# Value blocks and late output blocks of L2 and L3 multiplied as high and low halves, with all splits one to two steps sooner

## The chip, the cores and the metric

The kernel runs on all 8 cores of one Trainium2 chip, as one program on every core. Each core works on 2 of the 16 batches, that is on 128 rows of 512 columns, and no core talks to another. The metric is the device time of the slowest core in microseconds (us). The kernel before has a median of 328.29 us over 3 runs (328.08 to 328.73).

## The reference

A stream `x` (16 x 64 x 512, float32) goes through four layers, L0 to L3. Each layer is a cross attention on a context `ctx` and a feed-forward part (F0 to F3), each behind a layer norm and added to `x`:

```python
x = x + _L2_xattn_ref(_layernorm(x, axis=-1), ctx_4096, mask_1x1xSxS2_ff0, L2_xattn_Wq, ...)
x = x + _L2_ffn_ref(_layernorm(x, axis=-1), L2_ffn_router_w, L2_ffn_A, L2_ffn_B)
x = x + _L3_xattn_ref(_layernorm(x, axis=-1), ctx_4096, L3_xattn_Wq, L3_xattn_Wk, L3_xattn_Wv, L3_xattn_Wo)

# _L2_xattn_ref: 32 query heads, 8 of keys and values, 128 columns each
q = _rmsnorm((hidden_states @ Wq.T).reshape(...), q_norm_w)
k = _rmsnorm((cross_attention_states @ Wk.T).reshape(...), k_norm_w)
v = (cross_attention_states @ Wv.T).reshape(...)
probs = jax.nn.softmax(q @ k.T * scale + attention_mask, axis=-1)
return (probs @ v) @ Wo.T
```

L3 has the same form without the head norms, with 4 heads of keys and values, and its keys and values come from the context and the stream together (128 instead of 64 of them). All of it is float32.

## The kernel before

**Blocks.** Every weight matrix is cut into blocks of 512 x 512 (1 MB). A list `STREAM` names them in the order of their use: of L1, L2 and L3 each the eight query blocks `q 0` to `q 7`, the eight output blocks `o 0` to `o 7`, and key and value blocks (`L2 v 0`, `L2 v 1` stand after `q 1` and `q 2`). SyncE loads them in this order into a ring of 10 areas; block n waits until block n - 10 was used. A block costs four matmuls (one for each 128 rows of it) of 128 x 512.

**Two ways to multiply.** `stream_raw` (L970) multiplies the loaded float32 block as it is ("native" here): 4 matmuls, each of them two records in the trace. `stream` (L934) multiplies a "split" block: both operands are there as a high half in the type fp32r and a low half (the value less its high half), and the product is 12 matmuls of one record each, high x high, high x low and low x high, without low x low. The function `native` (L99) says which blocks go which way. The high half of the weights is made by ScalarE (`high_w`, L378: two activations of half a block), the low half by VectorE (`low_w`, L645: one subtraction over the block), which is written over the loaded block. Four areas hold high halves; the m-th split block waits for the use of the one four before it.

**Order.** Every engine has its own fixed list of work, in steps i = 0 to 11 for each attention (`attend`: L554 on ScalarE, L835 on VectorE, L1155 on TensorE). Step i of TensorE holds: `output(i-4)` (probabilities x values into `o_banks`), the query block q i with the scores of group i-2 inside it, the transposes of the query rows i-1 (`turn_rows`) and of the probabilities i-3 (`turn_probs`), and the output block o i-4. In L2, steps 1 and 2 have the value blocks v 0 and v 1 before the next query block. In steps 7 to 11 the next `output` and `scores` are put inside the output block (`next_parts`, L1240). A dense block writes one of two banks in turn; `bank_free` (L1001) waits until the block two before it was taken out of its bank, for a query block of L2 by `norm_heads` on VectorE (L703): a sum of the squares that ScalarE made, a root on ScalarE, and a multiplication into `rows`.

**ScalarE in a step:** `copy_o` (o_banks to the left operand of the output block), the split, `copy_queries`, `square_heads`, `copy_probs`, `exp_scores`, `norm_heads`. In steps 0 to 3 of L2 the order is its own (L558 to L573). **VectorE in a step:** `low_w`, `shift_scores` (L840), `take_rows` (L723), `probabilities` (L854); in steps 0 to 3 of L2 the low half comes last.

Which block is split in which step stands in `SPLIT_AT`; before, in L2 and L3 query blocks 4 to 7 are split in steps 2 to 5, and the two context blocks of L3 in steps 8 and 9 of L2.

```python
if block[1] == "q":
    return block[0] == "L0" or block[2] < PLAIN_QUERIES
return block[1] in ("o", "base") or block[2:] == ("x",) or block[0] in ("L0", "L1") or block[:2] == ("L2", "v")
```

Of the kernel before, what the change touches and what calls it, by code (L numbers as in the profile page):

```python
# [13 lines left out]
F32 = mybir.dt.float32  # L14
# [80 lines left out]
PLAIN_QUERIES = 4  # L95


def native(block):

    if block[1] == "q":  # L100
        return block[0] == "L0" or block[2] < PLAIN_QUERIES
    return block[1] in ("o", "base") or block[2:] == ("x",) or block[0] in ("L0", "L1") or block[:2] == ("L2", "v")
# [3 lines left out]

SPLIT_AT = {(lay_, i_): (lay_, "q", i_ + 2) for lay_ in LAYERS for i_ in range(PLAIN_QUERIES - 2, GROUPS - 2)}
SPLIT_AT.update({("L1", 8): ("L2", "k", 0), ("L1", 9): ("L2", "k", 1), ("L2", 8): ("L3", "k", "ctx"), ("L2", 9): ("L3", "v", "ctx")})
# [25 lines left out]
OUTS = GROUP_USES["L1"] + GROUP_USES["L2"] + GROUP_USES["L3"]  # L134
SUMS = ["L0", "F0", "L1", "F1", "L2", "F2", "L3", "F3"]


def build(nc, a, out):
    with ExitStack() as ctx:
# [30 lines left out]
        up = {"F0": sb("up_F0", 2 * D), "F2": sb("up_F2", D), "F3": sb("up_F3", D)}  # L170
# [12 lines left out]
        oT = [sb(f"oT{i}", GH * P)[:, :].rearrange("p (h r) -> p h r", h=GH) for i in range(2)]  # L183
# [40 lines left out]
        o_full, o_copied, wo_done = sem("o_full"), sem("o_copied"), sem("wo_done")  # L224
# [142 lines left out]
        def _(act):  # L367
# [115 lines left out]
            def copy_o(use):  # L483
                n = OUTS.index(use)
                act.wait_ge(o_full, n + 1)
                if n >= 2:
                    act.wait_ge(wo_done, n - 1)
                dst = oT[n % 2].rearrange("p h (b r) -> p b h r", b=BPC)
                nc.scalar.activation(dst, o_by_batch.rearrange("p b (h r) -> p b h r", h=GH), ACT.Copy).then_inc(o_copied, 1)  # L489
# [64 lines left out]
            def attend(lay):  # L554
                scale = 1.0 if lay != "L3" else float(HD) ** -0.5
                width = 4 * S if lay != "L3" else 4 * P
                for i in range(STEPS):
                    if lay == "L2" and i < LAG_O:  # L558
# [27 lines left out]
                    if lay == "L2" and i < GROUPS:  # L586
                        square_heads((lay, "q", i))
# [4 lines left out]
                    if lay == "L2" and i < GROUPS:  # L592
                        norm_heads((lay, "q", i))
# [15 lines left out]
            norm_heads(("L2", "k", 0))  # L609
            turned_keys("L2", 0)  # L610
# [21 lines left out]
        def _(dve):  # L632
# [202 lines left out]
            def attend(lay):  # L835
# [17 lines left out]

                def probabilities(use):  # L854
# [9 lines left out]
                for i in range(STEPS):  # L864
                    lead = i < (LAG_O if lay == "L2" else 2)
                    if not lead and i < GROUPS and not (lay == "L1" and i == LAG_S):
                        for n in split_in(lay, i):
                            low_w(n)
# [20 lines left out]
                    if lay == "L1" and i == LAG_S:  # L889
                        for n in split_in(lay, i):  # L890
                            low_w(n)
# [25 lines left out]
            take_rows(("L2", "k", 1))  # L917
            attend("L2")
# [14 lines left out]
        def _(pe):  # L933
# [221 lines left out]
            def attend(lay):  # L1155
# [3 lines left out]
                for i in range(STEPS):  # L1159
# [25 lines left out]
                    def output(g):  # L1185
# [3 lines left out]
                        if n >= 1:  # L1189
                            pe.wait_ge(o_copied, n)  # L1190
# [35 lines left out]
                    if lay == "L2" and i in VALUE_STEPS:  # L1226
                        dense_ctx((lay, "v", VALUE_STEPS.index(i)))
                    if 0 <= i - LAG_P < GROUPS - 1:
                        turn_probs(i - LAG_P)
                    if 0 <= i - LAG_O:  # L1230
# [6 lines left out]
                        if i == STEPS - 2:  # L1237
# [7 lines left out]
                        if GROUPS - 1 <= i < STEPS - 1:  # L1245
                            ahead[1] = next_parts
                        pe.wait_ge(o_copied, n + 1)
                        stream_raw(sum_bank[:, :], STREAM.index((lay, "o", g)), lambda h: oT[n % 2][:, h, :], g == 0, g == GROUPS - 1,
                                   ahead).then_inc(wo_done, 1)
# [112 lines left out]
```

## Time and profile before

| | value |
|---|---|
| median of 3 runs | 328.29 us |
| the profiled execution, its own time | 328.2 us |
| its span (first to last instruction, slowest core) | 326.1 us |
| spans of the 8 cores | 324.1 to 326.1 us |
| granted TensorE clock | 0.998 to 1.000 of full |
| busy: TensorE, VectorE, ScalarE | 95%, 52%, 35% |
| DMA | 71.89 MB, mean 220 GB/s |
| attention of L2 | from about 136 to 215 us |
| attention of L3 | from about 228 to 313 us |

A row of the timeline has the start in us from the span's start, the time in us, the engine, the line, the operation, the target and sources by name, the shape and how many instructions were merged; in square brackets stands how long the engine had been idle and what released it. PE is TensorE's matmul, PEld its weight load, DVE VectorE, ACT ScalarE. Ends of matmuls are modelled, so the time of a stretch on TensorE is read from start to start. A row of the groups has the busy time in us and the mean of one instruction in ns. A row of a stretch has its bounds and length, then the busy time (instructions) of PE, PEld, DVE, ACT and POOL, the granted clock, the busy share of the DMA engines and GB/s. `w_ring` is a native block, `w_high` and `w_low` are the halves of a split one; `rope_b` in L2 holds the squares.

### The profile page before, as it was taken

Reading aid. Unit: us, or ns where it says so; the run is one execution under the profiler, and the core shown is the slowest. Engines: PE = TensorE matmul, PEld = TensorE weight load, DVE = VectorE, ACT = ScalarE, POOL = GpSimd, SP = SyncE. Lnnn points to the kernel's source line nnn. Section 1 sums busy time; section 2 is a strip of 40 time slices with the busy share of each in tenths; the row PEclk is TensorE's granted clock in tenths of the full one; section 3 lists DMA queues with packets and bytes.
Section 4 is the critical chain, followed back from the end, with each engine's and each line's share of the span. In section 5 each row is a group of like instructions: output and inputs, shape, how many; then the busy total and the mean of one; then the engine's idle time right before and its main releaser. Section 6 shows DMA issues by size and latency. Waiting matters only on the chain.

```text
span 326.1 us, 3832 instructions; the slowest of 8 cores (324.1 to 326.1 us)
## 1 busy us (share of the span) xinstructions
PE 308.8 (95%) x1370; PEld 170.6 (52%) x1370; DVE 168.8 (52%) x303; ACT 115.4 (35%) x237; POOL 9.5 (3%) x15
## 2 busy tenths in 40 slices
PE   2999989989999999999999999998999999999996
PEld 2344544554556445544455665356445766665552
DVE  1205532799957563423797545734128855463121
ACT  3322212545322442443576344412233542223211
POOL 0000100001111001000000000000000000000010
PEclk9999999999999999999999999999999999999999
DMA  7999999999998568988867775707999474000000
GB/s 178 305 336 324 339 323 334 330 318 327 334 304 237 163 235 264 283 267 257 252 218 245 237 243 183 240 17 169 315 316 337 163 237 151 0 1 2 0 0 32
DMA packets 11966, 71.89 MB, mean 220 GB/s; under 512 B 1462, under 2 KB 2358, under 8 KB 3756
## 3 DMA queue, kind: packets, MB, share of 16 engines
q1 hardware_dynamic: 11792, 71.57, 69.4%
q8 instruction: 11, 0.18, 0.2%
q10 hardware_dynamic: 156, 0.08, 0.1%
q14 instruction: 7, 0.06, 0.1%
HBM read 71.38 MB, written 0.26 MB: 220 GB/s over the span
## 4 chain that ended last, share of the span: by engine, by line
PE 86%; DVE 4%; issue 4%; ACT 3%; DMA 1%; DVEq 0%; ACTq 0%
PE bank L977 49%; PE bank L1045 5%; PE o_banks L1195 5%; PE bank L952 5%; PE bank L959 5%; PE bank L946 4%; PE bank L1171 3%; PE bank L1181 2%; PE bank L1205 2%; DMA identity<-in_ident 1%; PE bank L1108 1%; ACT w_high L376 1%; PE bank L1101 1%; PE bank L1029 1%; PE bank L1057 1%
## 5 line engine op out<-in xcount | busy, mean ns | idle before, releaser
L977 PE MATMUL bank<-w_ring,oT 128*128 128x512 f32 x200 | 93.0, 599 | 0.2
L977 PE MATMUL bank<-w_ring,l_rows 128*128 128x512 f32 x136 | 63.1, 601 | 1.6 <-ACT l_rows L424 1.6
L977 PEld LDWEIGHTS bank<-w_ring,oT 128*128 128x128 f32 x200 | 35.4, 190 | 34.9 <-issue 32.8
L649 DVE TENSOR_TENSOR w_low<-w_ring,w_high 128x2048 fp32r<-128x2048 f32 x16 | 36.6, 2290 | 10.8 <-ACT w_high L376 10.6
L428 ACT ACTIVATE qT<-bank 128x512 f32<-128x512 f32 x25 | 14.9, 597 | 72.3 <-PE bank L1045 72.2
L977 PEld LDWEIGHTS bank<-w_ring,l_rows 128*128 128x128 f32 x136 | 24.1, 190 | 26.7 <-issue 24.8
L376 ACT ACTIVATE w_high<-w_ring 128x1024 fp32r<-128x1024 f32 x32 | 31.9, 1048 | 0.0
L489 ACT ACTIVATE oT<-o_banks 128x512 f32<-128x512 f32 x24 | 14.3, 594 | 26.5 <-PE o_banks L1195 26.3
L977 PE MATMUL bank<-w_ring,cT 128*128 128x512 f32 x48 | 22.1, 592 | 0.0
L1045 PEld LDWEIGHTS bank<-identity,rows 128*128 128x128 f32 x128 | 15.8, 141 | 12.0 <-issue 9.0
L1195 PE MATMUL o_banks<-pT,v 64*128 64x256 f32 (+1 forms) x96 | 19.7, 414 | 2.4 <-ACT pT L481 2.4
L672 DVE TENSOR_TENSOR x<-bank,x 128x512 f32<-128x512 f32 x8 | 5.5, 691 | 29.6 <-PE bank L977 19.0
L1195 PEld LDWEIGHTS o_banks<-pT,v 64*128 64x128 f32 (+1 forms) x96 | 10.7, 186 | 17.7 <-issue 11.2
L1045 PE MATMUL bank<-identity,rows 128*128 128x128 f32 x128 | 19.3, 273 | 0.4 <-DVE rows L701 0.4
L856 DVE TENSOR_REDUCE small<-s_sb 128x4 f32<-128x256 f32 (+1 forms) x24 | 12.2, 508 | 14.0 <-ACT s_sb L470 12.4
L392 ACT ACTIVATE small<-small 128x1 f32<-128x1 f32 (+1 forms) x21 | 6.2, 296 | 37.2 <-DVE small L659 32.8
L470 ACT ACTIVATE s_sb<-s_sb 128x256 f32<-128x256 f32 (+1 forms) x24 | 11.7, 489 | 18.4 <-DVE s_sb L852 18.4
L952 PE MATMUL bank<-w_high,xT_lo 128*128 128x512 f32 x48 | 15.5, 414 | 0.0
L708 DVE TENSOR_REDUCE small<-rope_b 128x4 f32<-128x512 f32 x10 | 6.8, 684 | 16.7 <-ACT rope_b L464 16.7
L481 ACT ACTIVATE pT<-bank 128x256 f32<-128x256 f32 (+3 forms) x28 | 12.1, 430 | 8.9 <-PE bank L1205 5.7
L959 PE MATMUL bank<-w_high,xT_hi 128*128 128x512 f32 x48 | 14.7, 428 | 0.0
L862 DVE TENSOR_TENSOR probs<-s_sb,small 128x256 f32<-128x256 f32 (+1 forms) x24 | 13.6, 569 | 0.8
(140 smaller groups left out, 324.8 us busy)
## 6 DMA issues: line engine op xcount, KB each, us to landing
w_ring<-in_w SPq DMA_DIRECT2D x64, 1024.0 KB, 7.8
packed<-in_packed SPq DMA_DIRECT2D x1, 512.0 KB, 25.5
up_F<-in_upF SPq DMA_DIRECT2D x2, 256.0 KB, 18.5
bias_F<-in_biasF SPq DMA_DIRECT2D x2, 256.0 KB, 20.9
gate_w<-in_gF SPq DMA_DIRECT2D x1, 504.0 KB, 20.0
up_F<-in_upF SPq DMA_DIRECT2D x1, 448.0 KB, 23.6
x<-in_x SPq DMA_DIRECT2D x1, 256.0 KB, 3.6
l_rows<-in_ctx SPq DMA_DIRECT2D x1, 256.0 KB, 4.4
```

Source lines behind the costliest of these rows:

```text
L376: nc.scalar.activation(high_area(n)[:, half], ring[n % RING][:, half], ACT.Copy).then_inc(w_hi, 1)
L428: nc.scalar.activation(dst, src, ACT.Copy, scale=scale).then_inc(turn_free, 1)
L489: nc.scalar.activation(dst, o_by_batch.rearrange("p b (h r) -> p b h r", h=GH), ACT.Copy).then_inc(o_copied, 1)
L649: nc.vector.tensor_tensor(low_area(n), ring[n % RING][:, :], high_area(n).bitcast(F32), ALU.subtract).then_inc(w_lo, 1)
L856: chain(nc.vector.tensor_reduce(sm, sv, AX_X, ALU.add))
L862: nc.vector.tensor_tensor(dst, sv, rc.unsqueeze(2).to_broadcast([P, 4, w]), ALU.mult).then_inc(p_ready, 1)
L946: yield nc.tensor.matmul(dst, lhs(c)[0], wlo[:, c, :], start=False, stop=last and not low and c == KC - 1)
L952: yield nc.tensor.matmul(dst, lhs(c)[1], whi[:, c, :], start=False, stop=last and bool(low) and c == KC - 1)
L959: nc.tensor.matmul(dst, lhs(c)[0], whi[:, c, :], start=first and c == 0, stop=False)
L977: ins = nc.tensor.matmul(dst, lhs(c), w[:, c, :], start=first and c == 0, stop=last and c == KC - 1)
L1045: ins = nc.tensor.transpose(dst, part, ident)
L1195: ins_ = nc.tensor.matmul(o_by_batch[:, b, :], of_b, p_[keys, b * 256:(b + 1) * 256] if wide else p_[keys, 0:256], start=True, stop=True)
```

## The change

Three things. L2's value blocks v 0 and v 1, L2's output blocks o 4, o 5, o 6 and L3's output blocks o 4 to o 7 are no longer native: nine blocks, each with two activations for its high half, one subtraction for its low half, and 12 fp32r matmuls in place of 4 float32 ones. The left operand of such an output block has halves too: `copy_o` writes `oT_hi`, and a new `low_o` on VectorE subtracts it from `o_banks` into `oT_lo`; the next `output` waits for this instead of for the copy. All splits of L2 and L3 go to other steps: q 4 to q 7 in steps 0 to 3, o 4 to o 6 in steps 4 to 6, L3's o 7 in step 8, v 0 in step 10 of L1, v 1 during the norms before L2. And the order of ScalarE and VectorE from step 4 on is new in L2 and L3: ScalarE does `exp_scores` before `copy_queries` and `copy_probs`, and the split last; VectorE takes the low half of the step before first; the last `turn_probs` of an attention stands before o 6 instead of inside it. The loads and the number of areas are unchanged, and all of L0, L1 up to step 9, and the feed-forward parts stay.

```diff
+SPLIT_OUTPUTS = {"L1": (), "L2": (4, 5, 6), "L3": (4, 5, 6, 7)}
...
-    return block[1] in ("o", "base") or block[2:] == ("x",) or block[0] in ("L0", "L1") or block[:2] == ("L2", "v")
+    if block[1] == "o":
+        return block[2] not in SPLIT_OUTPUTS[block[0]]
+    return block[1] == "base" or block[2:] == ("x",) or block[0] in ("L0", "L1")
...
-SPLIT_AT = {(lay_, i_): (lay_, "q", i_ + 2) for lay_ in LAYERS for i_ in range(PLAIN_QUERIES - 2, GROUPS - 2)}
-SPLIT_AT.update({("L1", 8): ("L2", "k", 0), ("L1", 9): ("L2", "k", 1), ("L2", 8): ("L3", "k", "ctx"), ("L2", 9): ("L3", "v", "ctx")})
+SPLIT_AT = {("L1", i_): ("L1", "q", i_ + 2) for i_ in range(PLAIN_QUERIES - 2, GROUPS - 2)}
+SPLIT_AT.update({(lay_, i_): (lay_, "q", i_ + PLAIN_QUERIES) for lay_ in ("L2", "L3") for i_ in range(GROUPS - PLAIN_QUERIES)})
+SPLIT_AT.update({(lay_, g_): (lay_, "o", g_) for lay_ in ("L2", "L3") for g_ in (4, 5, 6)})
+SPLIT_AT.update({("L1", 8): ("L2", "k", 0), ("L1", 9): ("L2", "k", 1), ("L1", 10): ("L2", "v", 0), ("L2", 8): ("L3", "k", "ctx"), ("L2", 9): ("L3", "v", "ctx")})
+SPLIT_AT["L3", 8] = ("L3", "o", 7)
...
-                dst = oT[n % 2].rearrange("p h (b r) -> p b h r", b=BPC)
+                dst = (oT_hi if use in SPLIT_OUTS else oT)[n % 2].rearrange("p h (b r) -> p b h r", b=BPC)
...
                         norm_heads((lay, "q", i))
+                        for n in split_in(lay, i):
+                            high_w(n)
                         if i in VALUE_STEPS:
                             values(lay, VALUE_STEPS.index(i))
+                        continue
+                    if lay != "L1" and LAG_O <= i < GROUPS:
+                        copy_o((lay, i - LAG_O))
+                        if lay == "L2":
+                            square_heads((lay, "q", i))
+                        exp_scores((lay, i - LAG_S), width, scale)
+                        copy_queries((lay, i - LAG_Q))
+                        copy_probs((lay, i - LAG_P), width)
+                        if lay == "L2":
+                            norm_heads((lay, "q", i))
+                        if i == GROUPS - 1:
+                            copy_o((lay, i + 1 - LAG_O))
                         for n in split_in(lay, i):
                             high_w(n)
+                        continue
+                    if lay != "L1" and i >= GROUPS:
+                        if i == GROUPS:
+                            copy_queries((lay, i - LAG_Q))
+                        if i < STEPS - 1:
+                            copy_probs((lay, i - LAG_P), width)
+                        if i == GROUPS:
+                            exp_scores((lay, i - LAG_S), width, scale)
+                        if i < STEPS - 1:
+                            copy_o((lay, i + 1 - LAG_O))
+                        if i == GROUPS:
+                            for n in split_in(lay, i):
+                                high_w(n)
+                            exp_scores((lay, i + 1 - LAG_S), width, scale)
+                        if lay == "L2" and i in (GROUPS + 1, GROUPS + 2):
+                            high_half(at("L3", "v", "ctx"), i - GROUPS - 1)
...
             norm_heads(("L2", "k", 0))
+            high_w(at("L2", "v", 1))
...
+                def low_o(use):
+
+                    n = OUTS.index(use)
+                    dve.wait_ge(o_copied, n + 1)
+                    hi, lo = [o[n % 2].rearrange("p h (b r) -> p b h r", b=BPC) for o in (oT_hi, oT_lo)]
+                    nc.vector.tensor_tensor(lo, o_by_batch.rearrange("p b (h r) -> p b h r", h=GH), hi.bitcast(F32), ALU.subtract).then_inc(o_lo, 1)
...
-                    if not lead and i < GROUPS and not (lay == "L1" and i == LAG_S):
+                    if lay != "L1" and LAG_O <= i:
+                        if LAG_O < i < GROUPS:
+                            for n in split_in(lay, i - 1):
+                                low_w(n)
+                        if i <= GROUPS:
+                            shift_scores((lay, i - LAG_S))
+                            if i < GROUPS:
+                                take_rows((lay, "q", i))
+                            probabilities((lay, i - LAG_S))
+                        if i + 1 - LAG_O in SPLIT_OUTPUTS[lay]:
+                            low_o((lay, i + 1 - LAG_O))
+                        if i == GROUPS:
+                            shift_scores((lay, i + 1 - LAG_S))
+                            probabilities((lay, i + 1 - LAG_S))
+                        if i > GROUPS:
+                            for n in split_in(lay, i - 1):
+                                low_w(n)
+                        continue
+                    if lay == "L1" and not lead and i < GROUPS and not (lay == "L1" and i == LAG_S):
...
             take_rows(("L2", "k", 1))
+            low_w(at("L2", "v", 1))
...
                         if n >= 1:
-                            pe.wait_ge(o_copied, n)
+                            last = OUTS[n - 1]
+                            pe.wait_ge(*((o_lo, nth(SPLIT_OUTS, last)) if last in SPLIT_OUTS else (o_copied, n)))
...
-                        dense_ctx((lay, "v", VALUE_STEPS.index(i)))
-                    if 0 <= i - LAG_P < GROUPS - 1:
+                        dense((lay, "v", VALUE_STEPS.index(i)), ctx_rows)
+                    if 0 <= i - LAG_P < (GROUPS - 1 if lay == "L1" else GROUPS):
                         turn_probs(i - LAG_P)
...
+                        if (lay, g) in SPLIT_OUTS:
+                            o_hi_ready = lambda c: c == 0 and pe.wait_ge(o_copied, n + 1)
+                            o_lo_ready = lambda c: c == 0 and pe.wait_ge(o_lo, nth(SPLIT_OUTS, (lay, g)))
+                            stream(sum_bank[:, :], at(lay, "o", g), lambda h: [o[n % 2][:, h, :] for o in (oT_hi, oT_lo)], g == 0, g == GROUPS - 1,
+                                   o_hi_ready, o_lo_ready, ahead).then_inc(wo_done, 1)
+                        else:
```

## Rows read from the trace of the kernel before

**Rows 1.** The page's first line and its table of busy time.

```profile
span 326.1 us, 3832 instructions; the slowest of 8 cores (324.1 to 326.1 us)
PE 308.8 (95%) x1370; PEld 170.6 (52%) x1370; DVE 168.8 (52%) x303; ACT 115.4 (35%) x237; POOL 9.5 (3%) x15
```

**Rows 2.** Groups of instructions, whole span: the low half and the high half.

```profile
L649 DVE TENSOR_TENSOR w_low<-w_ring,w_high 128x2048 fp32r<-128x2048 f32 x16 | 36.6, 2290 | 10.8 <-ACT w_high L376 10.6
...
L376 ACT ACTIVATE w_high<-w_ring 128x1024 fp32r<-128x1024 f32 x32 | 31.9, 1048 | 0.0
```

**Rows 3.** Timeline of TensorE before L2's attention: split key block, native query block q 1.

```profile
132.16 1.17 PE L959 MATMUL bank<-w_high,cT_hi 128*128 128x512 f32 x4
...
134.99 0.60 PE L1045 MATMUL bank<-identity,xn 128*128 128x128 f32 x4
...
139.88 3.60 PE L977 MATMUL bank<-w_ring,l_rows 128*128 128x512 f32 x8
143.32 0.60 PE L1045 MATMUL bank<-identity,rows 128*128 128x128 f32 x4
```

**Rows 4.** Timeline of TensorE, step 5 of L2: output, split q 5 with scores inside.

```profile
170.16 0.70 PE L1195 MATMUL o_banks<-pT,v 64*128 64x256 f32 x4
...
170.80 1.19 PE L959 MATMUL bank<-w_high,xT_hi 128*128 128x512 f32 x4
...
172.16 0.69 PE L1181 MATMUL bank<-kT,qT 128*64 128x64 f32 x16
...
172.77 0.97 PE L952 MATMUL bank<-w_high,xT_lo 128*128 128x512 f32 x3
...
174.50 0.60 PE L1045 MATMUL bank<-identity,rows 128*128 128x128 f32 x4
```

**Rows 5.** Timeline, steps 0 to 3 of L2: norms of the query rows, bank waits.

```profile
137.97 0.69 DVE L710 TENSOR_TENSOR rows<-bank,small 128x512 f32<-128x512 f32 x1 [0.60 <-ACT small L393]
...
140.37 0.69 DVE L708 TENSOR_REDUCE small<-rope_b 128x4 f32<-128x512 f32 x1 [1.71 <-ACT rope_b L464]
...
141.42 0.21 ACT L393 ACTIVATE small<-small 128x4 f32<-128x4 f32 x1
...
145.23 0.69 DVE L708 TENSOR_REDUCE small<-rope_b 128x4 f32<-128x512 f32 x1 [2.88 <-ACT rope_b L464]
...
146.52 0.69 DVE L710 TENSOR_TENSOR rows<-bank,small 128x512 f32<-128x512 f32 x1 [0.60 <-ACT small L393]
147.32 0.30 PEld L977 LDWEIGHTS bank<-w_ring,l_rows 128*128 128x128 f32 x2 [0.80 <-DVEq L713]
...
155.67 0.30 PEld L977 LDWEIGHTS bank<-w_ring,l_rows 128*128 128x128 f32 x2 [0.79 <-DVEq L713]
```

**Rows 6.** Busy time by stretch: step 5 of L2; L3 from o 4 to o 7.

```profile
170.16:178.69 8.53, 8.53 (x48) 5.08 (x47) 7.13 (x13) 4.89 (x10) 0.00 (x0) 1.00 0.75 245
294.54:313.07 18.53, 18.53 (x71) 9.84 (x70) 4.49 (x8) 4.93 (x9) 0.00 (x0) 1.00 0.00 1
```

**Rows 7.** Timeline of steps 8 to 10 of L2.

```profile
197.73 1.88 PE L977 MATMUL bank<-w_ring,oT 128*128 128x512 f32 x4
...
202.61 0.38 PE L1205 MATMUL bank<-identity,probs 128*128 128x128 f32 x2
...
202.81 2.29 DVE L649 TENSOR_TENSOR w_low<-w_ring,w_high 128x2048 fp32r<-128x2048 f32 x1 [2.74 <-ACT w_high L376]
202.83 1.88 PE L977 MATMUL bank<-w_ring,oT 128*128 128x512 f32 x4
...
207.34 0.30 PEld L977 LDWEIGHTS bank<-w_ring,oT 128*128 128x128 f32 x2 [0.91 <-ACT oT L489]
...
210.13 2.41 PE L977 MATMUL bank<-w_ring,oT 128*128 128x512 f32 x5
```

**Rows 8.** Timeline of TensorE, steps 9 and 10 of L3.

```profile
303.08 2.74 PE L977 MATMUL bank<-w_ring,oT 128*128 128x512 f32 x6
305.66 0.60 PE L1205 MATMUL bank<-identity,probs 128*128 128x128 f32 x4
```

More of the change, by code:

```diff
@@ L134 @@
 OUTS = GROUP_USES["L1"] + GROUP_USES["L2"] + GROUP_USES["L3"]
+SPLIT_OUTS = [u_ for u_ in OUTS if u_[1] in SPLIT_OUTPUTS[u_[0]]]
 SUMS = ["L0", "F0", "L1", "F1", "L2", "F2", "L3", "F3"]
@@ L169, in build @@
         m1, m2 = sb("m1", 4 * S), sb("m2", 4 * S)
-        up = {"F0": sb("up_F0", 2 * D), "F2": sb("up_F2", D), "F3": sb("up_F3", D)}
+        with nc.sbuf_tensor("up_F0", [P, 2 * D], F32) as up_f0:
+            up = {"F0": up_f0}
+        oT_lo = [sb(f"oT_lo{i}", GH * P, F32R)[:, :].rearrange("p (h r) -> p h r", h=GH) for i in range(2)]
+        up.update({"F2": sb("up_F2", D), "F3": sb("up_F3", D)})
         cores = sb("cores", P)
@@ L182, in build @@
         xT32 = probs[0][:, :].rearrange("p (c r) -> p c r", c=KC)
-        oT = [sb(f"oT{i}", GH * P)[:, :].rearrange("p (h r) -> p h r", h=GH) for i in range(2)]
+        oT, oT_hi = [], []
+        for i in range(2):
+            with nc.sbuf_tensor(f"oT{i}", [P, GH * P], F32) as whole_output:
+                oT.append(whole_output[:, :].rearrange("p (h r) -> p h r", h=GH))
+            oT_hi.append(sb(f"oT_hi{i}", GH * P, F32R)[:, :].rearrange("p (h r) -> p h r", h=GH))
         hm = sb("hm", 2 * P)
@@ L223, in build @@
         p_ready, pt_full, pt_ready = sem("probs_ready"), sem("pt_full"), sem("pt_ready")
-        o_full, o_copied, wo_done = sem("o_full"), sem("o_copied"), sem("wo_done")
+        o_full, o_copied, o_lo, wo_done = sem("o_full"), sem("o_copied"), sem("o_lo"), sem("wo_done")
         squared, act_step, eps_ready = sem("squared"), sem("act_step"), sem("eps_ready")
@@ L585, in attend @@
                         copy_queries((lay, i - LAG_Q))
-                    if lay == "L2" and i < GROUPS:
-                        square_heads((lay, "q", i))
                     if 0 <= i - LAG_P < GROUPS:
@@ L591, in attend @@
                         exp_scores((lay, i - LAG_S), width, scale)
-                    if lay == "L2" and i < GROUPS:
-                        norm_heads((lay, "q", i))
                     if GROUPS - 1 <= i < STEPS - 1:
@@ L888, in attend @@
                         probabilities((lay, i - LAG_S))
-                    if lay == "L1" and i == LAG_S:
+                    if lay == "L1" and i == LAG_S or wide and LAG_S <= i < LAG_O:
                         for n in split_in(lay, i):
@@ L1236, in attend @@
                         ahead = {}
-                        if i == STEPS - 2:
+                        if lay == "L1" and i == STEPS - 2:
                             ahead[0] = lambda: turn_probs(g + 1)
@@ L1246, in attend @@
                             ahead[1] = next_parts
-                        pe.wait_ge(o_copied, n + 1)
-                        stream_raw(sum_bank[:, :], STREAM.index((lay, "o", g)), lambda h: oT[n % 2][:, h, :], g == 0, g == GROUPS - 1,
-                                   ahead).then_inc(wo_done, 1)
+                        if (lay, g) in SPLIT_OUTS:
[4 more added lines that the diff above has]
+                        else:
+                            pe.wait_ge(o_copied, n + 1)
+                            stream_raw(sum_bank[:, :], at(lay, "o", g), lambda h: oT[n % 2][:, h, :], g == 0, g == GROUPS - 1,
+                                       ahead).then_inc(wo_done, 1)
             attend("L1")
```

## The prediction, made before the changed kernel was built or run

> **What bounds the kernel now.** I read the page first: TensorE is busy for 308.8 of 326.1 us and VectorE for half of it [rows 1], so what counts is the length of TensorE's own list and the few places where it waits. Then the timeline of TensorE from start to start, since ends are modelled. A native block without anything inside lasts 143.32 - 139.88 = 3.44 us, 0.43 a record; a split block 134.99 - 132.16 = 2.83 us [rows 3]. With scores inside (172.77 - 172.16 = 0.61) a split block lasts 174.50 - 170.80 - 0.61 = 3.09 us [rows 4]: an interruption costs it 0.26. Third, the places where TensorE is not the bound. Before q 2 and q 3 of L2 the weight load stands idle for 0.80 and 0.79, and what ends it is VectorE giving back a bank (L713) [rows 5]. In step 10 of L2 the load of o 6 waits 0.91 for the copy of its left operand, which had stood behind an exponential, a shift of scores and, at the head, a low half of 2.29 us [rows 7]. Last, the busy time of step 5 of L2: 7.13 of 8.53 us on VectorE [rows 6], so the middle steps are TensorE's, but with little to spare for a list in fixed order.
>
> **Output blocks of L2.** From 197.73 to 202.61, less an output of 170.80 - 170.16 = 0.64 and scores of 0.61 [rows 4], o 4 takes 3.63 us [rows 7]. o 5 and o 6 go from 202.83 to 210.13 and four more records, 1.72 [rows 3], so to 211.85: 9.02 us, less two outputs (1.28) and one transpose pair (202.83 - 202.61 = 0.22) [rows 7], 7.52 for both. After, each has one interruption, 3.09. Gain 0.54 + (7.52 - 6.18 = 1.34) = 1.88 us. In this the stall of step 10 is taken to go: the exponential of group 7 now comes with step 8, and the low half that stood before it comes after. That part of 1.34 above 2 x (3.44 - 3.09) = 0.70, 0.64 us, is the stall and is lost from the gain if another wait takes its place.
>
> **Output blocks of L3.** Six records in two blocks with a transpose behind them take 305.66 - 303.08 = 2.58 = 6 x 0.43 [rows 8], so an interruption costs a native block nothing here, and the four blocks hold 4 x 3.44 = 13.76 of the 18.53 us [rows 6]. After: three with an interruption and o 7 without one, 3 x 3.09 + 2.83 = 12.10. Gain 1.66 us. The last transposes stand ahead of o 6 instead of inside it: the same instructions.
>
> **A rule of the skill on this price.** The Trainium skill, FP8 and Floating Point Precision, TensorE Precision Notes, has true float32 take four passes. By passes a native block is 16 and a split one 12, which would make 3.44 into 2.58 and the seven output blocks worth 7 x 0.86 = 6.0 us, an estimate from that page; the rows agree in direction and show a split block at 2.83 to 3.09.
>
> **Value blocks: nothing.** v 0 and v 1 stand between a query block and one that needs its bank. From q 1 to q 2 the release on VectorE comes at 146.52 + 0.69 = 147.21, q 2 starts at 147.32; at q 3 the same wait again [rows 5]. A value block shorter by 3.44 - 2.83 = 0.61 [rows 3] makes this wait longer, and q 2 and q 3 start no sooner. I take 0 for both; if the release came sooner it would be 1.2 in all.
>
> **Their splits, and q 4's, on VectorE.** The low half of v 1 follows the rows of k 1, done at 137.97 + 0.69 = 138.66, and takes 2.29 [rows 2, 5]: to 140.95, where the sum of q 0's squares started at 140.37. So the norm of q 0 comes 0.6 later; q 0's root ended on ScalarE at 141.63 [rows 5] and now ends at 142.2. Behind it stand the two activations of q 4's high half, 2.0 us together (1.05 each [rows 2], the second starting a little before the first ends): 144.2. Only then can the low half of q 4 run, 2.29: to 146.5. It stands ahead of q 1's sum of squares, which started at 145.23. That is 1.2 late, less about 0.1 since VectorE starts an instruction before the recorded end of the last: 1.1. From this sum to q 2 are 147.32 - 145.23 = 2.09 us of chain without slack [rows 5], so q 2 starts 1.1 later. **Loss 1.1 us**, bounds 0 (the low half gone before the sum) and 2.3 (all of it). The next steps have the same list as before with another block's split, so the loss is carried on and neither grows nor is made good. The Trainium skill, TensorE: Matmul & The Clock Gate, on the array's architectural detail, calls the queues of VectorE and ScalarE strict first in, first out; that speaks against a split put early, and the wait at 207.34 [rows 7] agrees with it.
>
> **Middle steps.** From step 4 the exponential stands ahead of the copies of the queries and the probabilities. In step 4 of L2 the chain low half of q 7, shift, exponential, two copies ends about where the output needs it; I take 0.1, bounds 0 and 0.8. From step 5 the ring is: high half 2.0, low half 2.3 [rows 2], and then shift, exponential, two copies and a root. These are worth at most VectorE's other work in such a step, 7.13 - 2.29 = 4.84 [rows 2, 6], and I take 3.4, since the norm of the query rows and the probabilities lie outside the ring: 7.7, at most 9.1, against a step of 8.53 [rows 6]. Hidden; its cover is TensorE's step, 0.8 us of it.
>
> **The new subtraction.** low_o has no row. Nearest is the multiplication that reads a bank of 512 columns, 0.69 [rows 5]; the far end is the low half of a block with four times the elements, 2.29 [rows 2]. I take 0.69. It is hidden: from the end of an output to the next one TensorE has half a block (1.5), a transpose and half a block, 3.2 us, against a copy and a subtraction of at most 0.69 each, 1.4. VectorE is busy for 4.49 of 18.53 in L3 there [rows 6]. **L3's head:** low halves in steps 0 and 1 delay rows there as well, but three native blocks of 3.44 [rows 3] stand in the way of each need and no bank wait shows; I take 0, bounds 0 and 1.1 as in L2. **L1's end and loads:** the split of v 0 fits into the last output block (low half 2.29 within 3.44); 0. Loads are the same ones; a split waits for one only if it lands later than it did, 0.
>
> **Sum.** 1.88 + 1.66 - 1.1 - 0.1 = 2.34 us less. The profiled execution took 328.2 with a span of 326.1 [rows 1], 2.1 around it, unchanged: 325.9. The median, 328.29, stands 0.1 above it; I say 325.9. About 0.66 us, 0.2%, is what a measurement of this kernel can tell from no change.
>
> **Rivals.** (a) The head is free: VectorE's order costs nothing and the values count. Then 2.34 + 1.1 + 1.2 = 4.6 less, 323.6. For it: VectorE is idle for 2.88 before the sum of q 1's squares [rows 5]. Against: the high half is not there until 144.2. 0.14. (b) The ring of the middle steps is the bound: at 9.1, its far end, it costs 0.6 in each of three steps of L2 and the 0.8 of step 4 comes with it, 2.5 in all, which gives 328.3, no change. 0.08. (c) **Slower:** low_o takes the place of the stall. Each next output waits for it, seven times; all of it exposed costs 7 x 0.69 = 4.8, 330.8. It decides the sign from 0.33 exposed in each (2.34 / 7). Against: 1.8 of slack by the sum above. 0.06. (d) The clock falls. TensorE now stands 1.7 us before q 2, and the longest waits in these steps were 0.8 at a granted clock of 1.00 [rows 5, 6]. At 1.2 instead of 2.4 GHz each us of work takes two, so it decides the sign if 2.3 us of work run so; with twice that, 330.5. The Trainium skill's page on TensorE, in its part on the clock gate, says that an idle array falls to half clock. 0.04. (e) Blocks not split in time, so that the change does nothing of what it says: the loads have been 10 ahead; in (b)'s chance.
>
> **How the numbers follow.** Forecast 0.68. Its own range is 324.8 to 326.8: the head between 0 and 2.3, the stall of 0.64 kept or gone, a split block at 2.83 or 3.09, not all at one end. For 8 in 10 I reach towards (a) and (b): 324.0 to 327.3. Faster by over 0.2% (below 327.6): the forecast, (a) and a part of (b), 0.84; within 0.2%: 0.08; slower: (c), (d) less their mild ends, 0.08.
>
> **What would show it.** Right: records of w_high and w_low in place of native ones, 3.0 to 3.1 for o 4, o 5, o 6 of L2 without what is inside; a weight load before q 2 of L2 idle for over 1.5 us with VectorE as releaser; q 2 about 1.1 later than before counted from q 1; no wait longer than 0.3 before o 6; step 5 of L2 still 8.5. Wrong: a step 5 to 7 of L2 over 8.7, a weight load of an output waiting for low_o, a wait of over 0.3 in steps 1 to 4 of L3, or a granted clock below 0.99. The step I trust least is the head of L2.

## The result, and the profile after

The changed kernel runs at 0.9955 of the kernel before (95% interval 0.9937 to 0.9973), which on 328.4 us is 326.9: 1.5 us less. Measured a second time, together with the experiments, it came to 0.9915 (0.9886 to 0.9945), 2.8 us less. Forecast were 2.3. Some executions of every kernel, with one die or both at a lower clock throughout (0.91 in most of them), are slower as a whole, and the ratios and the counts of cores in this document leave them out.

Behind that small number lie a larger gain and a loss that only some cores have. The cores of the profiled run show it, each with its span and granted clock:

```profile
core 0: 324.4 us, clock 0.998
core 1: 322.1 us, clock 1.000
core 2: 320.1 us, clock 0.999
core 3: 321.4 us, clock 0.999
...
core 7: 323.2 us, clock 0.994
```

The kernel before had 324.1 to 326.1 and no core under 0.998. Core 7 is the one with a lower clock. Core 0 is the longest for another reason: its first matmuls waited 8.8 us for the identity matrix to land. Such a late start differs from run to run and from core to core, and the time is that of the slowest core, so I measure a stage between two fixed points on TensorE: from the transposes of `x` before L2's attention to those before F2, which hold all of L2, and from those before L3's attention to those behind it. A third length, from F0's transposes to the store of the result, is the body of the kernel. Inside a kernel these lengths agree within 0.1 us on all eight cores, unless the clock falls:

| stage | before | after, clock full | after, core 7 |
|---|---|---|---|
| L2 (with its attention) | 83.5 | 82.4 | 83.9 |
| L3 (with its attention) | 88.6 | 86.0 | 85.9 |
| body (from F0's transposes to the store) | 287.4 | 283.7 | 285.2 |

So seven cores gained 3.7 us in the body and core 7 gained 2.2.

The page's first line and busy time, against [rows 1], and the two groups of halves, against [rows 2] (core 0):

```profile
span 324.4 us, 3947 instructions; the slowest of 8 cores (320.1 to 324.4 us)
...
PE 301.6 (93%) x1406; PEld 177.1 (55%) x1406; DVE 193.2 (60%) x319; ACT 131.6 (41%) x255; POOL 9.5 (3%) x15
...
L690 DVE TENSOR_TENSOR w_low<-w_ring,w_high 128x2048 fp32r<-128x2048 f32 x25 | 57.1, 2288 | 11.5 <-ACT w_high L390 11.3
L390 ACT ACTIVATE w_high<-w_ring 128x1024 fp32r<-128x1024 f32 x50 | 49.7, 1048 | 0.0
```

Nine more blocks are split, at the durations of before. TensorE is busy 7.2 us less, and VectorE 24.4 more. The new instructions alone are 9 x 2.29 and the new subtraction, 7 times 0.69, together 25.4; the rows do not say where the other 1.0 went:

```profile
L900 DVE TENSOR_TENSOR oT_lo<-o_banks,oT_hi 128x512 fp32r<-128x512 f32 x7 | 4.8, 690 | 5.2 <-ACT oT_hi L503 5.2
```

**The head of L2**, the timeline of core 0 from the low half of v 1 to the start of q 2, against [rows 5]:

```profile
140.57 2.29 DVE L690 TENSOR_TENSOR w_low<-w_ring,w_high 128x2048 fp32r<-128x2048 f32 x1
...
142.78 0.68 DVE L749 TENSOR_REDUCE small<-rope_b 128x4 f32<-128x512 f32 x1
...
143.94 1.99 ACT L390 ACTIVATE w_high<-w_ring 128x1024 fp32r<-128x1024 f32 x2
...
145.08 0.60 PE L1112 MATMUL bank<-identity,rows 128*128 128x128 f32 x4
...
145.96 2.29 DVE L690 TENSOR_TENSOR w_low<-w_ring,w_high 128x2048 fp32r<-128x2048 f32 x1 [1.21 <-ACT w_high L390]
...
147.35 1.07 PE L1013 MATMUL bank<-w_low,cT_hi 128*128 128x512 f32 x4
148.17 0.68 DVE L749 TENSOR_REDUCE small<-rope_b 128x4 f32<-128x512 f32 x1
...
149.45 0.69 DVE L751 TENSOR_TENSOR rows<-bank,small 128x512 f32<-128x512 f32 x1 [0.60 <-ACT small L407]
150.25 0.30 PEld L1044 LDWEIGHTS bank<-w_ring,l_rows 128*128 128x128 f32 x2 [2.26 <-DVEq L754]
150.25 1.12 PE L1044 MATMUL bank<-w_ring,l_rows 128*128 128x512 f32 x2 [1.84 <-DVEq L754]
```

The low half of v 1 holds up q 0's sum of squares, q 4's high half comes behind the root, q 4's low half behind that, and q 1's sum (148.17) behind it. From the transposes at 145.08 to q 2 are 5.17 us; before they were 147.32 - 143.32 = 4.00 [rows 3, 5]. The loss is 1.17. TensorE, done with v 0 early, stands idle for 1.84 us.

**The clock behind it.** Core 7 in stretches (length, busy time of PE, PEld, DVE, ACT, POOL, granted clock, DMA):

```profile
144.00:148.40 4.40, 2.60 (x11) 1.57 (x9) 3.65 (x4) 2.38 (x5) 0.00 (x0) 1.00 0.90 251
148.40:151.80 3.40, 3.40 (x20) 1.78 (x19) 1.38 (x5) 0.90 (x2) 0.00 (x0) 0.50 0.89 272
151.80:156.00 4.20, 4.20 (x18) 2.70 (x17) 2.59 (x2) 1.39 (x3) 0.00 (x0) 1.00 0.13 21
```

Its q 2 started at 147.76, after the same wait. From 148.4 the granted clock is 0.50, that is 1.2 GHz, for 3.4 us, and then full again. Such a fall is called a dip from here on. It costs the core 83.9 - 82.4 = 1.5 us, and 1.6 on the two dipped cores of the next run: about half of the 3.4, as TensorE is busy all through.

**Steps 8 to 10 of L2**, against [rows 7] (core 0):

```profile
200.62 1.18 PE L1026 MATMUL bank<-w_high,oT_hi 128*128 128x512 f32 x4
...
202.19 0.70 PE L1263 MATMUL o_banks<-pT,v 64*128 64x256 f32 x4
202.83 0.69 PE L1248 MATMUL bank<-kT,qT 128*64 128x64 f32 x16
...
204.95 0.38 PE L1273 MATMUL bank<-identity,probs 128*128 128x128 f32 x2
205.09 1.18 PE L1026 MATMUL bank<-w_high,oT_hi 128*128 128x512 f32 x4
...
212.64 3.59 PE L1044 MATMUL bank<-w_ring,oT 128*128 128x512 f32 x8
```

From o 4 to o 7 are 212.64 - 200.62 = 12.02 us; before it was 211.85 - 197.73 = 14.12. Gain 2.10. o 4 takes 4.33 with an output (0.64) and scores (0.61): 3.08. The three blocks went from 3.63 + 7.52 = 11.15 to 9.23, that is 1.92; the rest of the 2.10 is in the two pairs of transposes, which take 205.09 - 204.95 = 0.14 and 0.13 where they took 0.22. The load of o 6 no longer waits.

**Steps 8 to 11 of L3**, against [rows 6, 8] (core 0; L1175 is the filler behind o 7):

```profile
295.13 1.18 PE L1026 MATMUL bank<-w_high,oT_hi 128*128 128x512 f32 x4
...
300.09 0.60 PE L1273 MATMUL bank<-identity,probs 128*128 128x128 f32 x4
300.45 1.18 PE L1026 MATMUL bank<-w_high,oT_hi 128*128 128x512 f32 x4
...
301.93 1.02 PE L1263 MATMUL o_banks<-pT,v 128*128 128x256 f32 x4
302.61 0.82 PE L1013 MATMUL bank<-w_low,oT_hi 128*128 128x512 f32 x2
...
308.30 1.10 PE L1026 MATMUL bank<-w_high,oT_hi 128*128 128x512 f32 x4
...
311.10 2.89 PE L1175 MATMUL bank<-cT_hi 128*128 128x512 f32 x12
```

311.10 - 295.13 = 15.97 us against 18.53 [rows 6]: 2.56 less, where I had forecast 1.66. Both stretches hold scores of 1.02; the three outputs take 2.77 before and 2.32 after, the two sets of transposes 0.88 and 0.71. What is left are the blocks themselves, which went from 13.86 to 11.92 (forecast: 13.76 to 12.10). The rest is in their neighbours: the output between two parts of o 5 takes 302.61 - 301.93 = 0.68 from start to start, and a set of four transposes 300.45 - 300.09 = 0.36. The same sets in the kernel with native output blocks (experiment 6) take 0.86 and 0.43.

### The profile page after: what moved, and what is told of

It is laid out like the page before. It is cut to its first block, busy times and chain, and to the rows that moved or that the text cites. A ratio compares the mean times of both kernels' runs of the same rounds, so it can differ in the third digit from the quotient of the medians.

```text
span 324.4 us, 3947 instructions; the slowest of 8 cores (320.1 to 324.4 us)
## 1 busy us (share of the span) xinstructions
PE 301.6 (93%) x1406; PEld 177.1 (55%) x1406; DVE 193.2 (60%) x319; ACT 131.6 (41%) x255; POOL 9.5 (3%) x15
## 4 chain that ended last, share of the span: by engine, by line
PE 82%; DVE 6%; ACT 4%; issue 4%; DMA 2%; DVEq 0%; ACTq 0%
PE bank L1044 39%; PE bank L1019 7%; PE bank L1026 7%; PE bank L1013 7%; PE o_banks L1263 5%; PE bank L1112 5%; PE bank L1238 3%; PE bank L1248 2%; DMA identity<-in_ident 2%; PE bank L1273 2%; DVE w_low L690 1%; PE bank L1175 1%; ACT w_high L390 1%; PE bank L1168 1%; PE bank L1096 1%
## 5 line engine op out<-in xcount | busy, mean ns | idle before, releaser
L1044 PE MATMUL bank<-w_ring,oT 128*128 128x512 f32 x144 | 66.5, 598 | 0.1
L690 DVE TENSOR_TENSOR w_low<-w_ring,w_high 128x2048 fp32r<-128x2048 f32 x25 | 57.1, 2288 | 11.5 <-ACT w_high L390 11.3
L390 ACT ACTIVATE w_high<-w_ring 128x1024 fp32r<-128x1024 f32 x50 | 49.7, 1048 | 0.0
L1044 PEld LDWEIGHTS bank<-w_ring,oT 128*128 128x128 f32 x144 | 25.6, 190 | 25.5 <-issue 24.3
L503 ACT ACTIVATE oT<-o_banks 128x512 f32<-128x512 f32 x17 | 10.1, 594 | 14.6 <-PE o_banks L1263 14.6
L1044 PE MATMUL bank<-w_ring,cT 128*128 128x512 f32 x32 | 14.9, 592 | 0.0
L1013 PE MATMUL bank<-w_low,xT_hi 128*128 128x512 f32 x48 | 13.9, 400 | 0.0
```

What stands on the lines that cost most here:

```text
L390: nc.scalar.activation(high_area(n)[:, half], ring[n % RING][:, half], ACT.Copy).then_inc(w_hi, 1)
L690: nc.vector.tensor_tensor(low_area(n), ring[n % RING][:, :], high_area(n).bitcast(F32), ALU.subtract).then_inc(w_lo, 1)
L1013: yield nc.tensor.matmul(dst, lhs(c)[0], wlo[:, c, :], start=False, stop=last and not low and c == KC - 1)
L1044: ins = nc.tensor.matmul(dst, lhs(c), w[:, c, :], start=first and c == 0, stop=last and c == KC - 1)
```

## The experiments

**1. The changed kernel again**, beside the next three.

> The changed kernel once more, as the measure for the others. My theory of what it does: seven split output blocks give 4.7 us, the low half of q 4 costs 1.2 at the head of L2, and on some cores TensorE, which stands about 2 us before q 2, is granted half clock for 3.4 us just behind it, which costs these cores 1.6 more. So cores without the dip should span about 321.5 us and those with it about 323.5, and the time, which is that of the slowest core, about 326.9. The rival, that the dips come from anywhere (chance, the longer fp32r stretches), has them at other places of the trace or on the kernel before as well.

Ratio 0.9915 (0.9886 to 0.9945), by it 325.6 us, less than the 326.9 expected; the spans came as expected. Together with the first measurement 23 of 80 cores had a granted clock of 0.992 to 0.995, at least one of every eight; their spans have a median of 323.5, the others' 321.3 to 321.5. In the traces of this kernel, the first and this one, three cores dipped, all for 3.4 us, and all of them right behind the start of q 2 (13.5 us from the transposes before L2): 148.4 with those transposes at 134.3, 147.9 with 133.9, 149.3 with 135.4. The kernel before has no such core among 144. So the rival, that the dips come from anywhere, falls.

**2. Only q 4's low half moved.**

```diff
                     if i == 1:
                         low_x({"L1": 2, "L2": 4, "L3": 6}[lay])
+                    if lay == "L2" and i == 1:
+                        low_w(at("L2", "q", 4))
...
-                        for n in split_in(lay, i):
+                        for n in split_in(lay, i) if i else []:
                             low_w(n)
```

> Only the low half of q 4 on VectorE is moved behind q 1's rows. Theory (VectorE's fixed order costs the head 1.2, and the wait it makes brings the half clock): q 2 starts 1.2 sooner, the wait before it falls from 2.0 to 0.8, no core dips, and the slowest core gains 1.2 + 1.6: 324.0. Rival 1 (the order costs 1.2 but the dips have nothing to do with the wait): 325.7. Rival 2 (the low half was hidden, the release waits for something else): no change, 326.9.

L2 81.3 instead of 82.4 on all eight cores, no dip among 40 cores, spans with a median of 320.2. The ratio, 0.9895 (0.9846 to 0.9945), has a wide interval; the stage length, the same on all cores, carries the verdict. The timeline shows q 1's sum no longer behind the low half:

```profile
145.32 0.69 DVE L749 TENSOR_REDUCE small<-rope_b 128x4 f32<-128x512 f32 x1 [2.27 <-ACT rope_b L478]
...
146.61 0.69 DVE L751 TENSOR_TENSOR rows<-bank,small 128x512 f32<-128x512 f32 x1 [0.60 <-ACT small L407]
...
147.41 1.13 PE L1046 MATMUL bank<-w_ring,l_rows 128*128 128x512 f32 x2 [0.68 <-DVEq L754]
148.05 2.29 DVE L690 TENSOR_TENSOR w_low<-w_ring,w_high 128x2048 fp32r<-128x2048 f32 x1
```

So the 1.1 us of the head are this one instruction's place, and rival 2 falls. The wait is 0.68 now. Rival 1 (dips unrelated to the wait) falls with the next run.

**3. The wait filled.** The schedule of the changed kernel with eight filler matmuls whose result nobody reads.

```diff
                         dense((lay, "v", VALUE_STEPS.index(i)), ctx_rows)
+                        if i == 1:
+                            keep_clock(8)
```

> The changed kernel with 8 matmuls of 128 x 512 into the idle scores bank between v 0 and q 2, 1.7 us by the rows of the same filler before F2. They take the wait away and nothing of the work: q 2 starts when it did. Theory (idleness brings the half clock): no core below 0.998, cores at 321.5, time 325.2. Rival (the dips have another cause): the same share of dipped cores and 326.9, or a little more for the filler.

L2 82.4 on all cores, exactly the length without a dip, and none of 88 cores under 0.998. Ratio 0.9894 (0.986 to 0.9929), an interval that overlaps that of the changed kernel; the stage and the clock carry the verdict. The fillers end where q 2 starts (core 2):

```profile
143.94 1.07 PE L1013 MATMUL bank<-w_low,cT_hi 128*128 128x512 f32 x4
144.85 1.98 PE L1175 MATMUL bank<-cT_hi 128*128 128x512 f32 x8
146.82 1.13 PE L1044 MATMUL bank<-w_ring,l_rows 128*128 128x512 f32 x2
```

Work that does nothing takes 1.6 us from the cores that would have dipped. So it is the idleness of TensorE before q 2 that brings the half clock. The Trainium skill, TensorE: Matmul & The Clock Gate, Part 1, says that the chip gates the array's clock to half by how busy it has been; these runs agree: 0.50 behind a wait of 1.8 us on some cores, 1.00 with the wait filled.

**4. The value blocks native again.**

```diff
-    return block[1] == "base" or block[2:] == ("x",) or block[0] in ("L0", "L1")
+    return block[1] == "base" or block[2:] == ("x",) or block[0] in ("L0", "L1") or block[:2] == ("L2", "v")
...
-SPLIT_AT.update({("L1", 8): ("L2", "k", 0), ("L1", 9): ("L2", "k", 1), ("L1", 10): ("L2", "v", 0), ...})
+SPLIT_AT.update({("L1", 8): ("L2", "k", 0), ("L1", 9): ("L2", "k", 1), ...})
...
-            high_w(at("L2", "v", 1))
...
-            low_w(at("L2", "v", 1))
...
-                        dense((lay, "v", VALUE_STEPS.index(i)), ctx_rows)
+                        dense_ctx((lay, "v", VALUE_STEPS.index(i)))
```

> The changed kernel with v 0 and v 1 native again, no split of them anywhere. Theory (values give nothing, their splits cost a little): the low half of v 1 no longer delays q 0's norm, so q 4's low half ends 0.5 sooner and q 2 starts 0.5 sooner; TensorE waits only about 0.8 before q 2, so no dip: cores 321.0, time 324.6. Rival (the value blocks give their 0.6 each): 1.2 more than the changed kernel on undipped cores, 322.7, time 325.5 or more.

L2 81.8, 0.6 less than with the halves, no dip among 40 cores, ratio 0.9863 (0.9823 to 0.9902). TensorE waits 0.49 before q 2. By the stage and the missing dips (the interval touches that of the changed kernel), undoing a part of the change makes it faster: in this place the value blocks' halves cost 0.6 us, and on some cores 1.6 more by the idleness that they leave.

**5. The value blocks alone**, on the kernel before.

```diff
-    return block[1] in ("o", "base") or block[2:] == ("x",) or block[0] in ("L0", "L1") or block[:2] == ("L2", "v")
+    return block[1] in ("o", "base") or block[2:] == ("x",) or block[0] in ("L0", "L1")
...
-SPLIT_AT.update({("L1", 8): ("L2", "k", 0), ("L1", 9): ("L2", "k", 1), ("L2", 8): ...})
+SPLIT_AT.update({("L1", 8): ("L2", "k", 0), ("L1", 9): ("L2", "k", 1), ("L1", 10): ("L2", "v", 0), ("L2", 8): ...})
...
             norm_heads(("L2", "k", 0))
+            high_w(at("L2", "v", 1))
...
             take_rows(("L2", "k", 1))
+            low_w(at("L2", "v", 1))
...
-                        dense_ctx((lay, "v", VALUE_STEPS.index(i)))
+                        dense((lay, "v", VALUE_STEPS.index(i)), ctx_rows)
```

> The kernel before with one part of the change alone: v 0 and v 1 as halves, v 0 split in step 10 of L1 and v 1 during the norms. Theory (q 2 and q 3 start when VectorE gives the bank back, whatever stands between): L2's attention as long as before, 83.5 us, TensorE waits 0.6 to 0.7 before each of the two, no core under 0.998 since the waits stay below 1, ratio 1.000. Rival (a shorter block is worth its 0.61 each): 1.2 less, 0.996.

L2 83.4 to 83.5 and the body 287.4: the kernel before to a tenth. Ratio 1.0017 (0.9959 to 1.0075), in itself too wide to tell 0 from 1.2 us; the stage lengths tell it. Where they went, before q 2 and before q 3:

```profile
147.49 1.12 PE L979 MATMUL bank<-w_ring,l_rows 128*128 128x512 f32 x2 [0.63 <-DVEq L714]
...
155.84 1.12 PE L979 MATMUL bank<-w_ring,l_rows 128*128 128x512 f32 x2 [0.64 <-DVEq L714]
```

Two blocks shorter by 0.6 and two waits of 0.63 and 0.64. No dip among 40 cores with waits of this length.

**6. The output blocks native again**, all else as in the change.

```diff
-SPLIT_OUTPUTS = {"L1": (), "L2": (4, 5, 6), "L3": (4, 5, 6, 7)}
+SPLIT_OUTPUTS = {"L1": (), "L2": (), "L3": ()}
...
-SPLIT_AT.update({(lay_, g_): (lay_, "o", g_) for lay_ in ("L2", "L3") for g_ in (4, 5, 6)})
...
-SPLIT_AT["L3", 8] = ("L3", "o", 7)
```

> The changed kernel with all seven output blocks native again, the splits of q 4 to q 7, the value blocks and the new order as in the change. Theory (outputs give 2.1 in L2, the stall before o 6 among it, and 2.6 in L3; the head loses 1.2 and a third of the cores dip): undipped cores 0.3 slower to 0.6 faster than before, since the new order alone takes the 0.6 stall, 325.0 us; dipped ones 326.8, the slowest core 329 and the ratio 1.002. Rival (the new order gives nothing without the halves): ratio 1.004.

L2 84.3, L3 88.5. 19 of 48 cores dipped, and on the three of them that the trace holds L2 is 85.8 to 85.9. Ratio 1.0071 (1.002 to 1.0122): without the output blocks the change is slower than the kernel before. My ratio of 1.002 was too low, since the new order brings only 1.17 - (84.3 - 83.5) = 0.4 of the loss back, not more than it. The stretch from o 4 to o 7 of L2 shows the same: it goes from 197.59 to 209.62 and four more records, 1.72, so to 211.34, 13.75 us against 14.12. The stall before o 6 was therefore worth 0.37, not the 0.64 of the prediction; most of the other 0.27 is what interruptions cost native blocks in L2, 0.20 for o 5 and 0.10 for o 6. The halves of the output blocks are worth 84.3 - 82.4 = 1.9 in L2 and 88.5 - 86.0 = 2.5 in L3. The neighbours of a native block (core 0):

```profile
301.70 1.03 PE L1261 MATMUL o_banks<-pT,v 128*128 128x256 f32 x4
302.56 1.88 PE L1042 MATMUL bank<-w_ring,oT 128*128 128x512 f32 x4
304.28 0.60 PE L1271 MATMUL bank<-identity,probs 128*128 128x128 f32 x4
304.71 1.88 PE L1042 MATMUL bank<-w_ring,oT 128*128 128x512 f32 x4
```

The output lasts 0.86 and the transposes 0.43 until the next native block, against 0.68 and 0.36 until a part of a split one.

**7. The new subtraction done twice.**

```diff
-                    nc.vector.tensor_tensor(lo, o_by_batch.rearrange("p b (h r) -> p b h r", h=GH), hi.bitcast(F32), ALU.subtract).then_inc(o_lo, 1)
+                    chain(nc.vector.tensor_tensor(lo, o_by_batch.rearrange("p b (h r) -> p b h r", h=GH), hi.bitcast(F32), ALU.subtract))
+                    nc.vector.tensor_tensor(lo, o_by_batch.rearrange("p b (h r) -> p b h r", h=GH), hi.bitcast(F32), ALU.subtract).then_inc(o_lo, 1)
```

> The changed kernel with low_o's subtraction done twice, 0.7 more on VectorE for each of the seven outputs, ahead of the release of o_banks. Theory (1.8 us of cover): the seven cost nothing or up to 0.3 in all, undipped cores 321.5, L3's attention 86.0. Rival (low_o stands on the path): 7 x 0.7 = 4.9 more, 326.4.

L2 82.7 to 82.8 and L3 86.4: 0.35 and 0.4 more, 0.8 of 4.9 us, where up to 0.3 was expected. Some 84% of it is hidden, and the cover is thinner than the 1.8 us that I had counted. No output waits for low_o itself. What is late is the shift of the scores, which stands behind low_o in VectorE's list: the exponential waits for it, and the copy of the probabilities, behind the exponential in ScalarE's list, is what the output in step 9 waits for:

```profile
210.35 0.42 ACT L484 ACTIVATE s_sb<-s_sb 128x256 f32<-128x256 f32 x1 [0.83 <-DVE s_sb L893]
210.67 0.37 ACT L495 ACTIVATE pT<-bank 128x256 f32<-128x256 f32 x1
...
211.09 0.70 PE L1264 MATMUL o_banks<-pT,v 64*128 64x256 f32 x4 [0.28 <-ACT pT L495]
```

Its ratio (0.9993, 0.9909 to 1.0078) says nothing by itself.

**8. A version that shortens the chain.** Steps 0 to 3 of L2 in another order on ScalarE and VectorE, and in the later steps of L2 VectorE's low halves behind the scores instead of ahead of them.

```diff
                     if lay == "L2" and i < LAG_O:
-                        if i >= LAG_Q:
-                            copy_queries((lay, i - LAG_Q))
...
                         square_heads((lay, "q", i))
                         if i == 0:
                             turned_keys(lay, 1)
-                        if i >= LAG_S:
-                            exp_scores((lay, i - LAG_S), width, scale)
+                        if i >= LAG_Q:
+                            copy_queries((lay, i - LAG_Q))
+                        if i >= LAG_P:
+                            copy_probs((lay, i - LAG_P), width)
                         norm_heads((lay, "q", i))
-                        for n in split_in(lay, i):
-                            high_w(n)
+                        if i >= LAG_S:
+                            exp_scores((lay, i - LAG_S), width, scale)
+                        if i == 1:
+                            high_w(at(lay, "q", 4))
                         if i in VALUE_STEPS:
                             values(lay, VALUE_STEPS.index(i))
+                        if i:
+                            high_w(at(lay, "q", 4 + i))
...
-                        if LAG_O < i < GROUPS:
+                        if wide and LAG_O < i < GROUPS:
                             for n in split_in(lay, i - 1):
                                 low_w(n)
...
                             low_o((lay, i + 1 - LAG_O))
+                        if lay == "L2" and i < GROUPS - 1:
+                            for n in split_in(lay, i - 1):
+                                low_w(n)
...
                             probabilities((lay, i + 1 - LAG_S))
+                        if lay == "L2" and i == GROUPS:
+                            low_w(at(lay, "o", 6))
...
                     if lead and lay == "L2":
+                        if i == 1:
+                            low_w(at(lay, "q", 4))
                         if LAG_S - 1 <= i < LAG_O - 1:
                             shift_scores((lay, i + 1 - LAG_S))
-                        for n in split_in(lay, i):
-                            low_w(n)
+                        if i > 1:
+                            low_w(at(lay, "q", 3 + i))
```

> A version that should beat both: the changed kernel, but in steps 0 to 3 of L2 ScalarE squares the new query rows before it copies the last ones and splits q 4 only in step 1, and VectorE takes q 4's low half after q 1's rows and the others one step later (o 6's in step 8). Theory (the chain from a query block to the release of its bank is the bound of steps 1 and 2): the chain shortens by about 0.8, so q 2 and q 3 start behind v 0 and v 1 without a wait and the value blocks count at last: 1.2 + 1.6 less than the changed kernel on undipped cores, L2's attention 79.7, no dip, time 322.5. Rival (the later low halves push scores and copies out, so the gain is lost in steps 3 to 5): L2's attention 81.3 as with only q 4's low half moved, time 324.2.

Ratio 0.9782 (0.9765 to 0.9799), 321.2 us on 328.4, no dip among 32 cores. L2 is 79.4, 3.0 below the changed kernel and 4.1 below the kernel before; the body 280.7. q 1's squares now start 0.2 after the transposes of step 1 begin, the bank is back before v 0 is done, and q 2 follows without a wait:

```profile
143.08 0.60 PE L1121 MATMUL bank<-identity,rows 128*128 128x128 f32 x4
...
143.28 0.60 ACT L478 ACTIVATE rope_b<-bank 128x512 f32<-128x512 f32 x1 [1.25 <-PE bank L1053]
...
145.30 0.69 DVE L753 TENSOR_TENSOR rows<-bank,small 128x512 f32<-128x512 f32 x1 [0.60 <-ACT small L407]
145.38 1.09 PE L1022 MATMUL bank<-w_low,cT_hi 128*128 128x512 f32 x4
...
146.30 1.02 PE L1053 MATMUL bank<-w_ring,l_rows 128*128 128x512 f32 x2
```

From the transposes to q 2 are 3.22 us; in the change 5.17, before 4.00. Here the value blocks' halves count, as their length is what is left. What each of the moved orders brings was not tried alone, but for q 4's low half (1.1, experiment 2).

## Why the prediction was right or wrong, point by point

The sign and roughly the size came out as forecast, the size partly by luck. The body gained 3.7 us, 1.4 more than forecast, mostly in L3's output blocks; a rival with a chance of 0.04 came true on some cores and took 1.6 of it back there.

- **Output blocks of L2, 1.88.** Measured 2.10 for the stretch, 1.92 of it in the blocks. A split block with an interruption was forecast at 3.09 and took 3.08. The stall before o 6 went, as forecast, but it was 0.37 and not 0.64 (experiment 6).
- **Output blocks of L3, 1.66. This step failed, by its size:** 2.56. I kept the neighbours at their old price. The blocks gave 1.94 (13.86 to 11.92), 0.28 more than forecast, the two outputs beside a half 0.45 and two sets of transposes 0.17. I had read what an interruption costs the block and not what the block costs the interruption.
- **Value blocks, 0.** Right, and shown by the value blocks alone: two waits of 0.63 in their place.
- **The head of L2, loss 1.1.** Right: 1.17, in the order that was named, v 1's low half, q 4's high half, q 4's low half, q 1's sum. Moving the one instruction took it away.
- **Middle steps, 0.1.** Step 5 of L2 takes 8.52 where it took 8.53, and the loss at the head is still 1.1 at step 8, so the 0.1 was not seen. Rival (b) did not occur.
- **The new subtraction, hidden.** It cost 0.69, as taken. The stretches hold no wait for it. Doubled, it costs 0.8 of 4.9, so rival (c) is wrong, but the slack is less than the 1.8 that I gave.
- **The clock, rival (d) at 0.04. This was misjudged.** I had named the place, the wait before q 2, at 1.7 us (it is 1.84), and argued from waits of 0.8 at full clock that a longer one would do no harm (the 0.8 of [rows 5] is idle time of the weight load, which is 2.26 now). It halves the clock for 3.4 us on 23 of 80 cores. Any one of eight such cores is enough, since the slowest counts. I had priced it as all or nothing for the sign and not as 1.6 us beside the forecast, and the sign that I gave, a granted clock below 0.99, does not catch it: a dipped core has 0.992 to 0.995 over its whole span. Forecast 2.3 less, measured 3.7 on an undipped core, and 1.5 and 2.8 by the ratios of the slowest core: what is between the body's gain and the ratios is the 1.6 of the dips, and the late starts of single cores, whose share the runs do not separate.
- **Rival (a)**, the head free and the values counting, is what the last version reaches by another order: 79.4 against the 80.1 that rival (a) would have had by these terms (82.4 - 1.1 - 1.2).

## What to carry to other kernels

A block that is shortened beside a wait for another engine gives nothing until that engine's chain is shorter; read the release before you price the block, and move what stands in that engine's list ahead of the release. A split that is put early must be placed against the list of every engine that it runs on, and 2.3 us of work ahead of a short instruction of a chain is 2.3 us less its slack. Time that TensorE gains and then spends waiting may cost the clock as well, and on eight cores the unluckiest one sets the time: reading the span and the granted clock of every core, and one stage between two fixed points, tells in a tenth of a microsecond what the ratio blurs.

## What the runs showed of the hardware that I had not expected

- A wait of TensorE of 1.8 us, in a stretch otherwise busy, brought the granted clock to 0.50 for 3.4 us on 23 of 80 cores of the changed kernel, and on 27 of 72 in experiments 6 and 7 that kept the wait; waits of 0.5 to 0.8 did it on none of 120 (experiments 2, 4, 5), nor did the same wait filled with idle matmuls (none of 88).
- Which cores dip does not look like chance. The four traces of kernels with the long wait (the changed kernel twice, experiments 6 and 7) hold nine dipped cores, each with its dip beginning 13.7 to 14.1 us after the transposes before L2. These nine took 29.0 to 29.5 us for the first stage, from the first transposes of `x` to F0's; the other 23 took 27.8 to 28.9. In the traces of experiments 2 to 5 nine cores took 29.0 to 29.4 as well, with the wait short or filled, and none dipped. So in these traces it took both, the long idle wait and a long first stage. What links the two stays open.
- Work next to a split block is cheaper than next to a native one: an output of 128 x 256 pieces 0.68 instead of 0.86 us from start to start, four transposes 0.36 instead of 0.43. These runs do not say why; a native block differs from a split one in type and in its weight loads, and that one of these is the cause was not tried.
- The stages of a kernel repeat to 0.1 us over eight cores, while the cores of one execution start their first work up to 5 us apart (4.5 to 9.9 us in experiment 7, each when the identity matrix has landed).
